# Setup block dissolved into the first layer, and normalisation, raw dt and GpSimd steps moved in two state-space layers

### What does this kernel compute?

```python
# conditioning, each layer: scale, shift (and a gate in layers 1 and 3)
shift, scale, gate = split(silu(c) @ W_ada + b_ada, 3)
# state-space layer
h = layernorm(x) * (1 + scale) + shift          # layer 3 also permutes the tokens
xm, z = split(h @ W_in, 2)
u = silu(causal_conv4(xm) + conv_b)
dt_r, Bm, Cm = split(u @ W_xp, [64, 80])
dt = softplus(dt_r @ W_dt + b_dt)
for t in range(512):
    hst = hst * exp(dt_t[:, None] * A) + (dt_t * u_t)[:, None] * B_t
    y_t = (hst * C_t).sum(states)
y = (y + u * D_param) * silu(z)
out = x + gate * (y @ W_out)
# layer 0: LN, q = softmax over features, k = softmax over tokens, v; q (k^T v); LN * (1+scale) + shift; silu; @ W_out; + x
```

### What was edited?

The setup block goes. Its loads, splits and coefficient work stand in layer 0's block, most of them behind the first batch's load or between the steps of its first and last batch; conditioning products are made with silu(c) as the stationary operand (4 matmuls of 512 columns for a layer), evacuated by ScalarE and turned by TensorE. In the state-space layers the LN's shift operation on VectorE and its four scaled copies on ScalarE become four operations on VectorE; the bias add of raw dt moves from ScalarE to VectorE, and ScalarE takes the absolute value from its result, three units later than before; softplus sums and GpSimd's dt u steps move two units back, and GpSimd's D steps go from units 52 to 55 to units 54, 56, 58 and 60.

```diff
-            setup_block(nc, io, keep, early)
-            linear_attention(nc, io, keep, early)
+        linear_attention(nc, io, keep)
 ...
 # layer 0, SyncE
+                sp.dma_start(rows[:], io["rows"][:, 0:4 * D].rearrange("o (r d) -> (o r) d", d=D)).then_inc(rows_in, 16)
+                sp.dma_start(x_in[:, 0, :, :], io["x"][0:T, :].rearrange("(k p) d -> p k d", p=P)).then_inc(x_ld[0], 16)
+                sp.dma_start(vecs[:], io["vecs"]).then_inc(vecs_in, 16)
+                sp.dma_start(cond_t[:], io["cond_t"]).then_inc(cond_in, 16)
+                sp.dma_start(mask_rest[:], io["mask_k"]).then_inc(mask_in, 16)
                 sp.dma_start(w[:], io["L0_w"]).then_inc(w_in, 16)
                 sp.dma_start(mask_t[:], io["mask_t"]).then_inc(w_in, 16)
 ...
+                cond_load("L0")
 ...
 # layer 0, TensorE
+                def cond_project(name):
+                    c = COND_AT[name]
+                    pe.wait_ge(cond_w_in[name], 16)
+                    for k in range(KE):
+                        last = pe.matmul(COND_BANK[name], silu_c[:, k, :], cond_w[:, k, c:c + 2 * D], start=(k == 0), stop=(k == KE - 1))
+                    last.then_inc(cond_mm, 1)
 ...
                     transposed(xn).then_inc(xn_tr, 1)
+                    if not has_prev:
+                        pe.wait_ge(silu_done, 1)
+                        cond_project("L0")
+                        pe.wait_ge(w_in, 32)
 ...
                     transposed(q[:].rearrange("p (k d) -> p k d", d=D)).then_inc(q_tr, 1)
+                    if not has_prev:
+                        cond_project("L1")
+                        cond_project("L2")
+                    if not has_next:
+                        pe.wait_ge(filled, 4)
+                        cond_project("L3")
+                        gate_project()
 ...
 # state-space layers, ScalarE
-                def ln_apply(b):
-                    act.wait_ge(shift_ok, b + 1)
-                    for t in range(TB):
-                        last = act.activation(x_in[:, t, :], x_in[:, t, :], ACT.Identity, scale=rstd[:, t:t + 1], bias=shift[:, t:t + 1])
-                    last.then_inc(xn_ok, 1)
 ...
-                def dt_raw(b, j):
-                    act.wait_ge(dt_mm, b * JB + j + 1)
-                    act.activation(dt_in[:, j, :], bank(b, "dt", j), ACT.Identity, bias=vec(vecs, L + "_dt_b")[:, j:j + 1])
-                    act.activation(work[:, j, :], bank(b, "dt", j), ACT.Abs, bias=vec(vecs, L + "_dt_b")[:, j:j + 1]).then_inc(dti_ok, 1)
+                def softplus_abs(b, j):
+                    act.wait_ge(dtr_ok, b * JB + j + 1)
+                    act.activation(work[:, j, :], dt_in[:, j, :], ACT.Abs).then_inc(dti_ok, 1)
 ...
-                    if s == 6: ln_apply(b)
 ...
-                    if s in (40, 42, 44, 46): dt_raw(b, (s - 40) // 2)
-                    if s in (41, 43, 45, 47): softplus_exp(b, (s - 41) // 2)
-                    if s in (42, 44, 46, 48): softplus_log(b, (s - 42) // 2)
+                    if s in (43, 45, 47, 49): softplus_abs(b, (s - 43) // 2)
+                    if s in (44, 46, 48, 50): softplus_exp(b, (s - 44) // 2)
+                    if s in (45, 47, 49, 51): softplus_log(b, (s - 45) // 2)
 ...
 # state-space layers, VectorE
-                def ln_shift(b):
-                    dve.wait_ge(rstd_ok, b + 1)
-                    dve.scalar_tensor_tensor(shift[:], moments[:, :, 0], -1.0, rstd[:], ALU.mult, ALU.mult).then_inc(shift_ok, 1)
+                def ln_apply(b, part):
+                    if part == 0:
+                        dve.wait_ge(rstd_ok, b + 1)
+                    for t in (2 * part, 2 * part + 1):
+                        last = dve.tensor_scalar(x_in[:, t, :], x_in[:, t, :], moments[:, t, 0:1], rstd[:, t:t + 1], ALU.subtract, ALU.mult)
+                    if part:
+                        last.then_inc(xn_ok, 1)
 ...
+                def dt_raw(b, j):
+                    dve.wait_ge(dt_mm, b * JB + j + 1)
+                    dve.tensor_scalar(dt_in[:, j, :], bank(b, "dt", j), vec(vecs, L + "_dt_b")[:, j:j + 1], None, ALU.add).then_inc(dtr_ok, 1)
 ...
-                    if s == 4: ln_shift(b)
+                    if s in (4, 5): ln_apply(b, s - 4)
 ...
+                    if s in (40, 42, 44, 46): dt_raw(b, (s - 40) // 2)
-                    if s in (44, 46, 48, 50): softplus_sum(b, p, (s - 44) // 2)
+                    if s in (46, 48, 50, 52): softplus_sum(b, p, (s - 46) // 2)
 ...
 # state-space layers, GpSimd
-                        if has_prep and s in (44, 46, 48, 50): dt_u(b + 1, 1 - p, (s - 44) // 2)
-                        if has_prep and s in (52, 53, 54, 55): skip_term(b + 1, s - 52)
+                        if has_prep and s in (46, 48, 50, 52): dt_u(b + 1, 1 - p, (s - 46) // 2)
+                        if has_prep and s in (54, 56, 58, 60): skip_term(b + 1, (s - 54) // 2)
 ...
 # state-space layers, TensorE: dt projections, dt u turns and the output projection wait for dtr_ok in place of dti_ok
-                        pe.wait_ge(dti_ok, b * JB + j)
+                        pe.wait_ge(dtr_ok, b * JB + j)
```

More of the change, by code:

```diff
@@ L98, in _ @@
                     sp.sem_clear(s)
[L101 to L216, removed]
-                    bias = vecs[:, VEC_LAYOUT[name + "_scale_b"][0]:VEC_LAYOUT[name + "_scale_b"][0] + DH]
-                    sbias = vecs[:, VEC_LAYOUT[name + "_shift_b"][0]:VEC_LAYOUT[name + "_shift_b"][0] + DH]
-                    w, bb = vec(vecs, f"{name}_ln{two}_w"), vec(vecs, f"{name}_ln{two}_b")
-                    v = ps[:, l, :].rearrange("p (q b) -> p q b", b=B)
-                    for h in range(DH):
-                        last = dve.tensor_scalar(raw[:, l, h, :], v[:, h, :], bias[:, h:h + 1], 1.0, ALU.add, ALU.add)
-                    chain.link(last)
-                    for h in range(DH):
-                        dve.tensor_scalar(raw[:, l, DH + h, :], v[:, DH + h, :], sbias[:, h:h + 1], None, ALU.add)
-                        dve.tensor_scalar(coef[:, l, 0, h, :], raw[:, l, h, :], w[:, h:h + 1], None, ALU.mult)
-                        last = dve.tensor_scalar(bias2[:, l, h, :], raw[:, l, h, :], bb[:, h:h + 1], None, ALU.mult)
-                    chain.link(last)
-                    for h in range(DH):
-                        last = dve.tensor_tensor(coef[:, l, 1, h, :], bias2[:, l, h, :], raw[:, l, DH + h, :], ALU.add)
-                    chain.link(last)
-                chain.end()
-                dve.wait_ge(gate_mm, 1)
-                dve.tensor_copy(gates[:], ps_gate[0:B, :, :]).then_inc(gate_out, 1)
-        sems.clear("setup_clear")
@@ L245, in linear_attention @@
         vecs, ident, ones, eps, coef = (keep[k] for k in ("vecs", "ident", "ones", "eps", "coef"))
-        row_stack, ones_b, k_left, k_right = (early[k] for k in ("row_stack", "ones_b", "k_left", "k_right"))
+        hb = lambda name, shape: ctx.enter_context(nc.sbuf_tensor("l0_" + name, shape, BF16))
+        row_stack, ones_b, k_left, k_right = hb("row_stack", [3, 4 * D]), hb("ones_b", [6, P]), hb("k_left", [6, D]), hb("k_right", [6, B, T])
+        rows, row_rest, row_parts = sb("rows", [4, D]), sb("row_rest", [4, D]), hb("row_parts", [4, 3, D])
+        mask_rest, mask_parts = sb("mask_rest", [B, T]), hb("mask_parts", [B, 3, T])
+        cond_t, silu_c, cond_w = sb("cond_t", [P, KE, B]), sb("silu_c", [P, KE, B]), sb("cond_w", [P, KE, COND_W])
+        cond_rows = sb("cond_rows", [B, 4, 2 * D])
+        gate_b, one_b, gates = sb("gate_b", [1, 2 * D]), sb("one_b", [1, B]), sb("gates", [B, 2, D])
+        raw, bias2 = sb("raw", [P, 4, 2 * DH, B]), sb("bias2", [P, 4, 2 * DH, B])
         w = sb("w", [P, DH, 4 * D])
@@ L285, in linear_attention, with turned_bank @@
         vv = ps_v[:].rearrange("p a (k d) -> p (a k) d", d=D)
+        cond_in, vecs_in, rows_in, mask_in, gate_b_in = sem("cond_in"), sem("vecs_in"), sem("rows_in"), sem("mask_in"), sem("gate_b_in")
+        cond_w_in = {name: sem("cond_w_" + name) for name in STYLE}
+        ident_ok, filled, ones_in, split, mask_split, mask_st, row_in, k_in = (
+            sem("ident_ok"), sem("filled"), sem("ones_in"), sem("split"), sem("mask_split"), sem("mask_st"), sem("row_in"), sem("k_in"))
+        silu_done, cond_mm, cond_out, cond_tr, coef_ok, steps_a, steps_b, gates_st = (
+            sem("silu_done"), sem("cond_mm"), sem("cond_out"), sem("cond_tr"), sem("coef_ok"), sem("steps_a"), sem("steps_b"), sem("gates_st"))
+        COND_BANK = {"L0": ps_v[0:B, 0, :], "L1": ps_k[0:B, 0, :], "L2": ps_k[0:B, 1, :], "L3": ps_k[0:B, 0, :]}
+        GATE_BANK = ps_k[0:B, 1, :]
+        def turned_bank(name):
+            if name == "L0":
+                return ps_v[:, 1, 0:2 * DH * B]
+            i = ("L1", "L2", "L3").index(name)
+            return ps_q[:, 0, i * 2 * DH * B:(i + 1) * 2 * DH * B]
         def batches(eng, body):
@@ L299, in _, with cond_load @@
                 sp.dma_start(mask_t[:], io["mask_t"]).then_inc(w_in, 16)
```

(148 more changed lines are left out.)

12 lines of the change are left out of this document (9 added, 3 removed).

### What does the profiler show before the change?

One profiled execution on the slowest core, in us unless ns is written; L12 is line 12 of the kernel. 1 busy time (PEld: TensorE's weight loads), 2 busy tenths in 40 slices (PEclk: granted clock), 3 DMA queues, 4 the chain that ended last, 5 costly groups with the idle time before them and its releaser, 6 DMA issues. The chain is left out here.

```text
span 3220.6 us, 43794 instructions
## 1 busy us (share of the span) xinstructions
PE 2539.0 (79%) x14356; PEld 1716.7 (53%) x14356; DVE 2266.4 (70%) x2983; ACT 2189.4 (68%) x3604; POOL 1709.5 (53%) x1285
## 2 busy tenths in 40 slices
PE   5878578888888889738888888947778778877885
PEld 4555356666767667612333333324566666656674
DVE  2444368887888887567777777626788788888783
ACT  0333389989988989614555555537988888878993
POOL 0000078888888889630000000016888888888895
PEclk8989799999999999968888999878999999999997
DMA  2000111111111111143444444011112111111111
GB/s 95 27 26 26 50 56 39 47 62 43 54 55 45 50 49 55 35 103 51 81 80 74 80 80 74 14 57 47 49 35 72 43 62 55 54 56 67 44 65 48
DMA packets 104230, 177.09 MB, mean 55 GB/s; under 512 B 10741, under 2 KB 91421, under 8 KB 95166
## 3 DMA queue, kind: packets, MB, share of 16 engines
q1 hardware_dynamic: 99775, 161.69, 19.1%
q0 software_dynamic: 4224, 12.59, 1.2%
HBM read 139.70 MB, written 34.14 MB: 54 GB/s over the span
## 5 line engine op out<-in xcount | busy, mean ns | idle before, releaser
L1027 POOL TENSOR_TENSOR l_h<-l_h,l_c_all 128x512 f32<-128x512 f32 x1024 | 1381.1, 1367 | 269.4 <-DVE l_h L949 252.8
L949 DVE TENSOR_TENSOR_SCAN l_h<-l_dA,l_ps_dbu 128x512 f32<-128x512 f32 x1024 | 1213.4, 1209 | 342.3 <-ACT l_dA L839 172.6
L1202 PE MATMUL l_ps_dbu<-ident,l_dub 128*128 128x128 f32 x4096 | 653.2, 284 | 227.1 <-ACT l_dub L825 149.8
L825 ACT ACTIVATE l_dub<-l_duT,l_b_tok 128x512 f32<-128x512 f32 x1024 | 727.3, 715 | 84.7 <-PE l_ps_dbu L1202 77.4
L839 ACT ACTIVATE l_dA<-l_dt,l_a_neg 128x512 f32<-128x512 f32 x1024 | 728.2, 715 | 0.2
L1177 PE MATMUL l_ps_y<-ident,l_h 128*128 128x128 f32 x4096 | 645.0, 282 | 25.2 <-POOL l_h L1027 18.6
L1202 PEld LDWEIGHTS l_ps_dbu<-ident,l_dub 128*128 128x128 f32 x4096 | 488.5, 145 | 285.9 <-DVE l_h L949 148.8
L1177 PEld LDWEIGHTS l_ps_y<-ident,l_h 128*128 128x128 f32 x4096 | 503.6, 146 | 167.1 <-issue 95.1
L1639 ACT ACTIVATE l_probs<-l_ring 128x512 f32<-128x512 f32 x512 | 284.9, 598 | 310.4 <-PE l_ring L1763 307.5
L1472 DVE TENSOR_REDUCE l_q_max<-l_ring 128x1 f32<-128x512 f32 x512 | 327.8, 682 | 150.9 <-PE l_ring L1756 146.2
L980 POOL DMA_INDIRECT l_x_in<-x_dram,l_idx_x x32 | 36.3, 1135 | 746.1 <-DMA l_idx<-in_idx 739.7
(11 more groups left out here) (236 smaller groups left out, 3081.0 us busy)
## 6 DMA issues: line engine op xcount, KB each, us to landing
l_c_all<-c_rows_dram SPq DMA_DIRECT2D x64, 1024.0 KB, 4.7
l_res<-x_dram SPq DMA_DIRECT2D x24, 512.0 KB, 5.6
parts_dram<-l_parts SPq DMA_DIRECT2D x48, 256.0 KB, 2.7
l_qs<-parts_dram SPq DMA_DIRECT2D x48, 256.0 KB
l_ks<-parts_dram SPq DMA_DIRECT2D x48, 256.0 KB
l_x_in<-x_dram SPq DMA_DIRECT2D x16, 512.0 KB, 5.0
x_dram<-l_res SPq DMA_DIRECT2D x16, 512.0 KB, 3.0
su_cond_w<-in_cond_w SPq DMA_DIRECT2D x1, 5120.0 KB, 15.1
```

The costliest lines, as they stand in the source:

```text
L825: return act.activation(dub[:, n % 2, t, :], duT[:, p, t, :], ACT.Copy, scale=b_tok[:, p, t, n:n + 1])
L949: dve.tensor_tensor_scan(h[:, h_slot(s), :], dA[:, s % DA_RING, :], ps_dbu[:, dbu_slot(s), :], 0.0, ALU.mult, ALU.add).then_inc(scan_ok, 1)
L1027: pool.tensor_tensor(h[:, h_slot(s), :], h[:, h_slot(s), :], c_all[:, (n // C_GROUP) % 2, n % C_GROUP, :], ALU.mult).then_inc(hc_ok, 1)
L1202: last = pe.transpose(ps_dbu[:, dbu_slot(s), t * P:(t + 1) * P], dub[:, n % 2, t, j * P:(j + 1) * P], ident[:])
```

### How fast was the old version?

| | before |
|---|---|
| time, median of 3 | 3218.99 us (3209.97 to 3224.61) |
| profiled execution | 3222.26 us, span 3220.6 us |
| TensorE matmul busy | 2539.0 us (79%) |
| VectorE busy | 2266.4 us (70%) |
| ScalarE busy | 2189.4 us (68%) |
| GpSimd busy | 1709.5 us (53%) |

### What was expected?

The prediction took a serial chain to bound the front and mostly ScalarE, with the loop through the rings, the state-space layers: 3219 - 42 - 67 = 3110 us, 8 times in 10 between 3065 and 3160.

### Faster or slower?

New time over old: 0.984, so faster.

The changed kernel takes 3168.43 us (median of 4, 3165.53 to 3170.86) against 3221.8 us of the kernel before beside it: ratio 0.984, 95% interval 0.981 to 0.987. That is 53 us or 1.7% less, half of the 109 us that were forecast, and outside the stated range. That the kernel would get faster came true.

What follows compares the result with a forecast made beforehand.

Steps and rivals of the forecast that it cites:

- The front: Kernel start: layer 0's first normalisation some 57 us earlier, about 15 us of conditioning and waits coming back, 42 us net.
- As one-tensor operations they should not be held up: State-space layers: the four normalisation operations replacing VectorE's shift cost 1.4 us a batch, steady like the convolution's first tap.
- The 4.2 us a batch: State-space layers: gain counted from VectorE's 1.4 us less and ScalarE's 5.1 plus 3.5 us, 16 times, 67 us.
- The raw dt operation: State-space layers: VectorE takes over the raw dt bias add, four times a batch at 0.6 us, 2.4 us together.
- ScalarE's relief: State-space layers: ScalarE, bounding most before the scan, loses 5.1 us of work a batch plus 3.5 us of idle.
- The relief by raw dt: State-space layers: raw dt's part of ScalarE's lost work, 4 x 0.681 us a batch.
- The way to the other side: State-space layers: VectorE waits for raw dt and is held in the normalisation, 10 us a batch, 3335 us; slower 0.02.
- GpSimd keeps its load: State-space layers: GpSimd's work stays unchanged, given as the ground for counting 4.2 us a batch.

### Why was the forecast wrong?

**The main cause, outright.** 109 us were forecast and 53 came. The front gave what it should, and a little more. In the state-space layers 67 us were forecast and about 4 came by the medians (some 10 by the traces), because the new normalisation on VectorE is held behind GpSimd just as the old shift was: 64 operations that take 0.41 us when free took 125.3 us together, up to 12.9 us each. With the same operations in a form that is never held (533 ns, none above 539; a probe, as its values are not those of the normalisation) the kernel took 3124.65 us instead of 3168.43. A batch was then 4.8 us shorter in layer 1 and 4.6 us in layer 3 than before the change, where 4.2 had been forecast; with the held form it was 1.9 and 0.5 us shorter.

**The front: right.** The forecast was 57 us earlier, 15 back, 42 net. In the traces the first normalisation came 58.1 us earlier, and layer 1 began 44.8 us earlier, so 13 went back. With the dissolved setup alone the kernel took 3172.86 us against 3223.49, 50.6 us less.

**"As one-tensor operations they should not be held up": the step that failed.** The prediction let four operations with one tensor operand stand in for the old shift and took them as free of the hold. It rested on the convolution's first tap, a one-tensor operation from SBUF to SBUF with a mean of 577 ns in a stretch of layer 1, which was called steady. The whole trace of the kernel before says otherwise, of the tap and of a normalisation of the very form and size in layer 2:

```profile
L899 DVE TENSOR_SCALAR l_work<-l_conv_in,vecs x64: 512/541/2687, 381.2 to 3012.8; 128x512 f32<-128x512 f32 x64
...
L1434 DVE TENSOR_SCALAR l_x_in<-l_x_in,l_moments,l_rstd x32: 392/396/13917, 1376.1 to 1920.1; 128x256 f32<-128x256 f32 x32
```

In layer 1 no tap took more than 742 ns, but in layer 3 twelve of 32 took 2.6 to 2.7 us. The layer 2 operation of 13.9 us ran from 1383.72 to 1397.63, and GpSimd filled a tile from 1383.70 to 1397.48. So the tail stood in the trace, outside the stretch that was read and behind a mean. The shift's spread from 162 ns to 11.2 us had been put down to the right cause, GpSimd's queue, with the wrong condition, two tensor operands. The replacement should have been costed as held. VectorE's busy time was to fall by 1.4 us a batch; over the kernel it rose from 2266.4 to 2348.0 us.

The Trainium skill, page SBUF — State Buffer, section "Who interferes with whom", says that VectorE and GpSimd contend for a second pair of ports, which one of them holds for the whole of its instruction, that `tensor_scalar` can take it in its two-port modes, and that the form that also writes its accumulator does not. On who is held the traces agree: 380 ns to 12.9 us without the accumulator, 511 to 539 ns with it. By the same page, section "Summary: rules for kernel authors", the second instruction waits until the first has finished; here the measurement decides, and VectorE waited for a whole row of GpSimd instructions, from 2778.58 to about 2791.2 us.

**The 4.2 us a batch: a choice and not a sum.** The prediction had VectorE at 1.4 us less and ScalarE at 5.1 + 3.5 = 8.6 us less a batch, and took 4.2 without saying how it follows; VectorE's figure alone would have given 16 x 1.4 = 22 us. That the kernel without holds came near 4.2 is therefore partly luck. The raw dt operation, put at 0.6 us, measured 0.73 us.

**ScalarE's relief: right in kind, wrong in worth.** ScalarE lost its copies, and units 8 to 14 of a batch (a unit is one state of one group of 128 channels) fell by 3.4 us in layer 1 and 3.3 in layer 3. With the old normalisation put back into the changed kernel they took 11.5 and 12.4 us again, in place of 8.7 and 8.9, so the copies are the cause. The longer hold in units 4 to 7 took 1.1 us of it in layer 1 and 3.1 us in layer 3. The relief by raw dt, put at 2.7 us of ScalarE's work a batch, was worth next to nothing: units 40 to 55 took 31.1 us before and 31.8 after in layer 1. Two things go against each other there. The raw dt units themselves got a little faster (17.9 to 17.2 us): in them scan, raw dt, dt projection and products follow each other, and where TensorE had waited for ScalarE it now waits for VectorE, as the changed kernel's timeline shows (two units from scan to scan, 683.91 to 688.01, take 4.10 us; before, 729.85 to 734.49, they took 4.64 us):

```profile
683.91 1.22 DVE L990 TENSOR_TENSOR_SCAN l_h<-l_dA,l_ps_dbu 128x512 f32<-128x512 f32 x1 [1.11 <-PE l_ps_dbu L1243]
...
685.05 0.72 DVE L948 TENSOR_SCALAR l_conv_in<-l_misc,vecs 128x512 f32<-128x512 f32 x1
...
685.83 1.12 PE L1172 MATMUL l_misc<-l_x_dbl,l_w_dt 64*128 64x512 f32 x2 [1.08 <-DVE l_conv_in L948]
...
688.01 1.22 DVE L990 TENSOR_TENSOR_SCAN l_h<-l_dA,l_ps_dbu 128x512 f32<-128x512 f32 x1 [1.11 <-PE l_ps_dbu L1243]
```

And the softplus sums, moved two units later, kept VectorE busy for 65.4 us over the kernel in place of 52.5: 0.8 us a batch, a term that the prediction put at nothing. Why they take longer there is not settled by a run of their own.

**The way to the other side** (held in the new normalisation as in the old, and TensorE waiting for raw dt, 10 us a batch) was the right mechanism with the wrong price. Both happened. But the new normalisation kept VectorE busy for 125.3 us where the old shift, which went at the same time, had taken 87.7: 2.4 us a batch more and not 10; and ScalarE's lost work paid for that.

**"GpSimd keeps its load": true, but its timing seems to count.** GpSimd was busy for 1709.5 us before and 1707.3 after. With the dt and GpSimd steps moved and the old normalisation kept, the shift took 7.4 us in the median against 5.8 with the steps where they had been, and the kernel took 3178.25 against 3172.86 us, a difference that is not clear of noise.

**How much a hold is worth.** Taking the shift off VectorE, with the same arithmetic on ScalarE, gave 34.8 us (3178.25 to 3143.46). Freeing the normalisation gave about 44 us for 86 us of VectorE's busy time. A hold empties GpSimd's queue; without it the queue is carried into the convolution, where the first tap, one more TENSOR_SCALAR from SBUF to SBUF, now meets it: the taps took 95.1 us in place of 64.4, the longest 6.7 us in place of 2.7, and the convolution of layer 3 took 36.1 us in place of 32.6. So the price of one hold is less than its length as long as the next operation can be held. Not settled is whether the dt moves cost or give anything once nothing is held: that was not tried.

### What carries over to other kernels?

Before a small VectorE operation is replaced by another, compare minimum, median and maximum of each form over the whole trace and in every layer, and not the mean of one stretch: an operation of 162 ns that sometimes takes 11 us is held, and whatever stands in its place must be of a form whose longest duration is near its shortest beside the same neighbour. In these traces the holds of the shift and of the normalisation lasted until GpSimd's row had its first gap, so their length follows from the neighbour's backlog at that unit. Moving the operation to ScalarE paid here (34.8 us); a place where GpSimd has just waited should do as well, which was not tried. Count only part of a hold as gain: it also lets the other engine catch up, and the next operation of a form that can be held may take it over.

### What did the runs show of the hardware that was not expected?

- The shift and the normalisation on VectorE, from SBUF to SBUF, were held behind up to eleven GpSimd instructions in a row, the one already running included, and released only at the first gap: 12.9 us for 0.4 us of work, 11.2 us for four elements a partition.
- Adding an accumulator output to the same operation makes it slower when free (533 against 413 ns) and kept all 64 from being held: 3124.65 against 3168.43 us for the kernel.
- In the convolution's units the operations with two SBUF tensors were not held (716 to 833 ns for all 192 before the change) although 145 of them started while a GpSimd instruction was running. There the other side paid: the GpSimd products that overlap one took 1.69 us in the median, the others 1.28. Why these pass and the four-element shift, also with two SBUF tensors, does not, stays open.
- Freeing one held operation made another longer: the convolution's first tap, at most 2.7 us in the changed kernel, took up to 6.7 us in both kernels in which nothing of the normalisation was held on VectorE any more.
